# Adding both halves-sums of a second chunk per tile on VectorE, with the folding's product moved to ScalarE

### What does this kernel compute?

```python
row, col = np.triu_indices(33, k=1)
inner = x[:, row] * x[:, col]                                    # 528 pairs x 128
fm = relu(einsum('bpd,ad->bpa', inner, attn_W) + attn_b)
scores = einsum('ba,bpa->bp', gnn_feature, fm)
attn = softmax(scores, axis=1)
attn_output = einsum('bp,bpd->bd', attn, inner) * 100.0
z = concatenate([gnn_feature, attn_output], axis=1)
h = relu(concatenate([z, gnn], axis=1) @ W_top1 + b_top1)
h = relu(h @ W_top2 + b_top2)
y = h @ W_top3
```

### Which lines change?

Chunks 3 and 5 of each tile now get the third sum, and `score` skips one of its two matmuls per step in both. The third sum is issued three steps behind, directly behind the products of the next step, ahead of that step's `add_halves`. Of the folding, VectorE makes the inverse of the sum one step earlier than before, ScalarE the product (an activation with a scale, ahead of the fourth step's relus in the tile's second chunk), and VectorE the wrapped part in the third chunk.

```diff
-ONE_SUM = 5
+PAIRS_BEHIND = 3
+ONE_SUMS = (3, 5)
...
-        FOLD_STEPS = 3
+        FOLD_STEPS = 2
...
+            def begin_fold(t):
+
+                positive(act, w_stored, 16 * t)
+                act.wait_ge(fold_step, FOLD_STEPS * (t + 1))
+                act.activation(folded[:], skew_read[:, 0:FM, 1:F], ACT.Copy, scale=inv_sum100[:, 0:1]
+                               ).then_inc(fold_begun, 1)
...
                     if n % CHUNKS == 1 and n > 1 and j < 2:
                         exp(n // CHUNKS - 1, j)
+                    if n % CHUNKS == 1 and n > 1 and j == 3:
+                        begin_fold(n // CHUNKS - 1)
                     relu(R * n + j, n, n % 2, j)
...
+                if n == L1:
+                    begin_fold(TILES - 1)
...
-            def fold(t):
-
+            def invert_sum(t):
 
                 dve.wait_ge(exp_ready, 2 * t + 2)
                 dve.tensor_scalar(sum100th[:], row_sum[:, 0:1], row_sum[:, 1:2], 0.01, ALU.add, ALU.mult
                                   ).then_inc(fold_step, 1)
                 dve.wait_ge(fold_step, FOLD_STEPS * t + 1)
                 dve.reciprocal(inv_sum100[:], sum100th[:]).then_inc(fold_step, 1)
-                positive(dve, w_stored, 16 * t)
-                dve.wait_ge(fold_step, FOLD_STEPS * t + 2)
-                dve.tensor_scalar(folded[:], skew_read[:, 0:FM, 1:F], inv_sum100[:, 0:1], None, ALU.mult
-                                  ).then_inc(fold_step, 1)
-                dve.wait_ge(fold_step, FOLD_STEPS * t + 3)
+
+            def fold_wrapped(t):
+
+                dve.wait_ge(fold_begun, t + 1)
                 wrapped = skew_read[:, F - SHIFTS:F, F:FX].rearrange("p k i -> p i k")
...
                         multiply(STEPS * t + m, m, parity, j)
+                        behind = m - PAIRS_BEHIND
+                        if behind // R in ONE_SUMS:
+                            add_pairs(STEPS * t + behind, t, behind // R % 2, behind % R, behind // R)
                         if j == 0:
                             place_signs(n, k)
                         if softmax and k == 1 and j == 0:
                             find_max(t - 1)
+                        if wrap and k == 0 and j == 0:
+                            fold_wrapped(t - 1)
                         if type(t) is not int or t > 0 or type(c) is not int or m >= SUM_BEHIND:
-                            s, old_k, old_j = STEPS * t + m - SUM_BEHIND, k if j >= SUM_BEHIND else 1 - k, (j - SUM_BEHIND) % R
-                            add_halves(s, old_k, old_j)
-                            if (m - SUM_BEHIND) // R == ONE_SUM:
-                                add_pairs(s, t, old_k, old_j)
-                        if softmax and k == 1 and j == 3:
-                            fold(t - 1)
+                            add_halves(STEPS * t + m - SUM_BEHIND, k if j >= SUM_BEHIND else 1 - k, (j - SUM_BEHIND) % R)
+                        if softmax and k == 1 and j == 2:
+                            invert_sum(t - 1)
...
-                two_chunks(t, parity, 2, mixes[1])
+                two_chunks(t, parity, 2, mixes[1], wrap=later)
...
-                one_sum = n % CHUNKS == ONE_SUM
+                one_sum = n % CHUNKS in ONE_SUMS
                 if one_sum:
-                    pe.wait_ge(crossed, R * (n // CHUNKS + 1))
+                    pe.wait_ge(crossed, R * (len(ONE_SUMS) * (n // CHUNKS) + ONE_SUMS.index(n % CHUNKS) + 1))
```

More of the change, by code:

```diff
@@ L181, in build @@
         g_shift = sb("g_shift", [P, B // 2])
-        g_cross = sb("g_cross", [P, R * TILES])
+        g_cross = sb("g_cross", [P, len(ONE_SUMS), R * TILES])
         ids_sb = sb("ids_sb", [P, IDS + TILES + 2], I32)
@@ L267, in build @@
         fold_step = sem("fold_step")
+        fold_begun = sem("fold_begun")
         folded_ready = sem("folded_ready")
@@ L563, in _ @@
             of_tile = g_sign[:].rearrange("p (t s j) -> p j t s", t=TILES, j=PAIRED)
[L564 to L567, removed]
+            for i, c in enumerate(ONE_SUMS):
+                of_one = of_tile[:, :, :, R * c:R * (c + 1)]
+                dve.tensor_tensor(g_cross[:, i].rearrange("p (t s) -> p t s", t=TILES), of_one[:, 0], of_one[:, 1],
+                                  ALU.mult).then_inc(g_step, 1)
+            dve.wait_ge(g_step, G_STEPS + len(ONE_SUMS))
             def multiply(s, m, tile_parity, parity):
@@ L597, in add_halves, with add_pairs @@
                                              op0=ALU.mult, op1=ALU.add).then_inc(sum_ready, 1)
-            def add_pairs(s, t, k, j):
+            def add_pairs(s, t, k, j, c):
                 first, second = [high[:, high_slot(k, j), pair] for pair in range(PAIRED)]
                 dve.wait_ge(sum_ready, SLOTS + PAIRED * (s + 1))
-                dve.scalar_tensor_tensor(out=second, in0=first, scalar=g_cross[:, bass.ds(R * t + j, 1)], in1=second,
+                dve.scalar_tensor_tensor(out=second, in0=first, scalar=g_cross[:, ONE_SUMS.index(c), bass.ds(R * t + j, 1)], in1=second,
                                          op0=ALU.mult, op1=ALU.add).then_inc(crossed, 1)
@@ L646, in finish_mix, with two_chunks @@
                 dve.tensor_reduce(out, mixed[:], AX.X, ALU.add).then_inc(ao_ready, 2)
-            def two_chunks(t, parity, c, mixes, softmax=False):
+            def two_chunks(t, parity, c, mixes, softmax=False, wrap=False):
                 for k in range(2):
@@ L692, in _ @@
                 if n == L1 - 1:
-                    fold(TILES - 1)
+                    invert_sum(TILES - 1)
+                    fold_wrapped(TILES - 1)
                 for u in late_mixes(n):
```

### Where does the old version spend its time?

One profiled execution on the slowest core, in us unless ns is written; L12 is line 12 of the kernel. 1 busy time (PEld: TensorE's weight loads), 2 busy tenths in 40 slices (PEclk: granted clock), 3 DMA queues, 4 the chain that ended last, 5 costly groups with the idle time before them and its releaser, 6 DMA issues.

```text
span 2242.8 us, 94282 instructions
## 1 busy us (share of the span) xinstructions
PE 2222.9 (99%) x41952; PEld 1327.4 (59%) x41952; DVE 2136.8 (95%) x1987; ACT 1725.8 (77%) x2379; POOL 1070.2 (48%) x536
## 2 busy tenths in 40 slices
PE   8999999999999999999999999999999999999998
PEld 4555565565555655555566665655555565655654
DVE  7899999999999999999999999999999999999983
ACT  6777877877877777877877877777877877877772
POOL 8844444545436436445545446546444555446000
PEclk9999999999999999999999999999999999999999
DMA  5112121121211212121121212212122121211103
GB/s 176 56 41 64 55 68 45 52 71 46 75 40 58 72 42 69 56 58 56 51 60 58 73 36 61 73 35 76 53 58 60 51 59 58 70 41 54 50 30 95
DMA packets 125739, 134.67 MB, mean 60 GB/s; under 512 B 79744, under 2 KB 80400, under 8 KB 124688
## 3 DMA queue, kind: packets, MB, share of 16 engines
q1 hardware_dynamic: 108432, 93.96, 14.2%
q0 software_dynamic: 16896, 34.64, 6.1%
HBM read 83.44 MB, written 45.10 MB: 57 GB/s over the span
## 4 chain that ended last, share of the span: by engine, by line
PE 99%; ACT 0%; DVE 0%; DMA 0%; issue 0%; SPq 0%; DVEq 0%
PE raw L761 81%; PE scores L777 10%; PE raw L732 3%; PE raw L714 2%; PE raw L844 1%; PE raw L815 1%; PE raw L840 0%; ACT products L511 0%; DMA high<-in_gnn_t 0%; PE scores L732 0%; ACT high L432 0%; DVE products L690 0%; DVE mixed L642 0%; PE raw L719 0%; DVE high L595 0%
## 5 line engine op out<-in xcount | busy, mean ns | idle before, releaser
L761 PE MATMUL raw<-products,attn_wt 128*32 128x264 f32 x32768 | 1846.8, 386 | 0.5 <-ACT high L432 0.3
L761 PEld LDWEIGHTS raw<-products,attn_wt 128*32 128x32 f32 x32768 | 1078.3, 110 | 744.8 <-issue 3.9
L381 POOL DMA_INDIRECT x_turn<-in_tables,ids_sb x512 | 1046.2, 2043 | 779.4 <-PE raw L714 634.7
L576 DVE TENSOR_TENSOR products<-xt 128x2112 f32<-128x2112 f32 x512 | 1203.1, 2350 | 5.4 <-issue 5.4
L432 ACT ACTIVATE low<-raw,small_sb 128x528 f32<-128x528 f32 x1024 | 717.8, 701 | 290.7 <-PE raw L761 259.9
L432 ACT ACTIVATE high<-raw,g_shift,g_size 128x528 f32<-128x528 f32 x1024 | 810.9, 792 | 143.9 <-PE raw L761 47.0
L595 DVE SCALAR_TENSOR_TENSOR high<-low,g_low,high 128x528 f32<-128x528 f32 x1024 | 741.0, 761 | 32.0 <-ACT high L432 30.6
L777 PE MATMUL scores<-high,sign_col 128*32 128x264 f32 x3840 | 238.8, 388 | 1.8 <-DVE high L595 1.8
L777 PEld LDWEIGHTS scores<-high,sign_col 128*32 128x32 f32 x3840 | 119.5, 110 | 82.3 <-issue 2.3
L381 POOL DMA_INDIRECT x_last<-in_tables,ids_sb x16 | 18.4, 1149 | 220.9 <-PE raw L714 220.3
L646 DVE TENSOR_REDUCE ao<-mixed 128x1024 f32 (+1 forms) x64 | 78.2, 1222 | 8.6 <-DVE mixed L642 1.0
(11 more groups left out here) (52 smaller groups left out, 239.3 us busy)
## 6 DMA issues: line engine op xcount, KB each, us to landing
x_scratch<-x_turn SPq DMA_DIRECT2D x128, 256.0 KB, 3.6
x_mix<-x_scratch SPq DMA_DIRECT2D x128, 256.0 KB
x_turn<-in_tables,ids_sb POOLq DMA_INDIRECT x512
weights_scratch<-folded SPq DMA_DIRECT2D x16, 512.0 KB, 2.6
w_rows<-weights_scratch SPq DMA_DIRECT2D x64, 128.0 KB, 3.6
layer_scratch<-xt SPq DMA_DIRECT2D x1, 3072.0 KB, 13.7
high<-layer_scratch SPq DMA_DIRECT2D x2, 1024.0 KB, 6.2
high<-in_gnn_t SPq DMA_DIRECT2D x4, 256.0 KB, 5.3
```

What stands on the lines that cost most here:

```text
L381: return pool.indirect_dma_start(out, None, table, bass.IndirectOffsetOnAxis(ap=ids_sb[:, at:at + 1], axis=0))
L576: dve.tensor_tensor(products[parity][:].rearrange("p (q s i) -> p q s i", q=Q, i=F), left, right, ALU.mult).then_inc(products_ready, 1)
L761: last = pe.matmul(raw[UNITS * q:UNITS * (q + 1), at_ring + c, 0:HALF], attn_wt[:, UNITS * w:UNITS * (w + 1)], products[j][:, at:at + HALF ...
```

### How long did it take before?

| | |
|---|---|
| time, median of 3 runs | 2243.74 us (2242.79 to 2244.41) |
| the profiled execution | 2244.56 us, span 2242.8 us |
| TensorE busy | 2222.9 us (99%) |
| VectorE busy | 2136.8 us (95%) |
| ScalarE busy | 1725.8 us (77%) |
| GpSimd busy | 1070.2 us (48%) |
| granted TensorE clock | 1.0 throughout |

### Faster or slower?

New time over old: 1.0039, so close to no change.

The kernel after takes 2252.52 us (median of 6 runs, 2250.89 to 2253.7) against 2244.07 us for the kernel before: 1.0039 times the time before, 95% interval 1.0027 to 1.005. It is slower.

A forecast was written before the change was run, and what follows sets the result against it. VectorE was to replace TensorE as limit, its net 20.5 us of work filling 20.9 us of waits, leaving nearly all of TensorE's 15.9 us unrealised; the first two tiles might yield 1 to 2 us. Forecast 2,242 us, range 2,232 to 2,253.

The forecast's parts named there:

- Score matmuls: Score matmuls on TensorE: 256 of 3,840 records go at 62.2 ns each, 15.9 us off, 1.0 us a tile.
- VectorE would become the limit: VectorE, 293 to 2177 us: net 20.5 us more work, about 1,883.6 of 1,884 us, so it replaces TensorE as limit.
- the sums' waits: Added sums on VectorE: the 7.5 us they waited, mostly for the halves before them, should go with the three-step delay.
- The price of an added sum: Added sums on VectorE: 0.69 us each from start to next start, 38.6 us for 56 more.
- all of VectorE's old waits become work, and no new wait comes: VectorE's waits for ScalarE, 14.9 + 6.0 = 20.9 us, absorb the 20.5 us of net added work.
- its case for the other side: VectorE still waits, also for ScalarE's product; TensorE waits for products about 0.7 us a tile: 2,254 us; slower 0.25.

### Why was the prediction wrong?

**The main cause.** The kernel became slower because the change filled VectorE completely and at the same time gave it a new wait: for the folding's product on ScalarE, 0.6 to 1.3 us in each tile, 12.3 us over fourteen tiles. With the product and VectorE's wrapped part each issued one step earlier, and all else the same, the kernel takes 2236.31 us instead of 2252.52: 16.2 us less, and 0.9965 (0.9951 to 0.9979) times the kernel before. That run also takes away a second wait, TensorE's for the folded weights (below). What VectorE's wait costs by itself is shown where the product is early, the weights are early too, and VectorE asks for the product so soon that it has to wait: 24.1 us more of waiting made 24.5 us more of time. And with only the first of the step's two sums put ahead of the wrapped part, which covers most of the wait and brings the weights no earlier (the wrapped part ends 0.7 us behind the product in both kernels), the kernel takes 2242.45 us, 10.1 us less for 10.0 us less wait; some 3 us of this, though, came in the last tile, from TensorE's wait there.

**Score matmuls: right, but not collected.** The prediction took 256 of 3,840 matmul records away, 15.9 us of TensorE. They did go: 3,584 are left, and the group's busy time fell by 12.8 us.

**VectorE would become the limit: right, but its time was put too high.** The prediction added 38.6 us for 56 more sums, took away the product and the sums' waits, and came to 1,883.6 us for a stretch of 1,884, so that nearly nothing of TensorE's saving would be left. Freed of the new wait, the tile takes 134.36 us, 0.55 us less than the 134.91 before, against the 0.9 us a tile by which the score matmuls are shorter in that kernel (238.8 to 224.6 us in all), and VectorE is nearly full there (0.8 us idle a tile, 0.7 of them ahead of the reductions). The price of an added sum by its start-to-start distance, 0.69 us, was right (0.68), and the vanishing of the sums' own waits too. What the sum left out is that the other 64 sums of a tile also come closer together when they hardly wait any more: busy from start to start for 0.689 us each before and 0.679 after, 0.6 us a tile.

**The step that failed: all of VectorE's old waits become work, and no new wait comes.** The prediction said that VectorE "would need about 1,883.6 us for a stretch that took 1,884" and set the waits to zero. The old waits did go (20.9 us fell to 2.7 us), but the term for the new one was left at nought, and it measured 12.3 us in that stretch. The prediction named this wait, but only in its case for the other side, at 2,254 us, in which TensorE waits for products about 0.7 us a tile. That the kernel after came out near this figure is half luck: TensorE's waits for products measured 4.7 us in the fourteen tiles, and 7.8 us more stood ahead of the mixing matmuls, which that case did not have. The diff and the timeline before could have warned of the wait: the product is issued right behind the relu that VectorE's next sums wait for, so VectorE, which already ran close behind the relus, was bound to wait for a good part of the product's length, which measured 1.17 us.

**A second bound was not seen at all.** The prediction looked at the folding as work and not as the start of a round trip. The wrapped part ended about 3 us closer to the mixing matmuls than before (8.1 us ahead instead of about 11 us in one tile), and the weights have to go to DRAM and come back in that time. TensorE now waits ahead of the mixing matmuls, 8.5 us in all where it was 0.3, each time until 0.1 us after the last load of the weights landed. In the kernel after this bound lies just under VectorE's wait. With the first sum put ahead of the wrapped part, six of thirteen tiles became as short as with the folding earlier (134.2 us), so there it did not bind; in five others TensorE went on waiting 0.4 to 1.2 us ahead of the mixing. In the last tile of the kernel after it does bind: a wait of 2.01 us, a granted clock of 0.90 and 0.88 in the stretches of 8 us of that wait and behind it, and a tile 2.9 us longer than before. It binds as soon as VectorE is relieved without moving the folding forward: with the wrapped part behind both sums of its step the kernel takes 2257.0 us; with the second chunk's sums left out, 2253.91 us.

**What the parts of the change are worth.** The added sums with the folding left on VectorE change nothing, 2245.83 us, ratio 1.0008 (0.9999 to 1.0018): TensorE's saving is there, but VectorE's 135.10 us a tile set the pace. The move to ScalarE is worth 9.5 us more, but only if the product is issued early enough; where the change issued it, it cost 6.7 us.

**What stays open.** With the second chunk's sums left out, the tile grew by 0.64 us and the waits ahead of the mixing matmuls explain 0.47 us; the rest was not traced. No run took all of VectorE's wait away and left the weights exactly where the kernel after has them, so the 16.2 us are not split exactly between the two waits: 10.1 us went when most of VectorE's wait was covered, some 3 us of them in the last tile with TensorE's wait, and the other 6.1 us when what was left of both waits was removed. Why the weights took longer to come back in some tiles than in others (the last load landed 7.9 to 10.1 us after the wrapped part in the kernel after) was not traced either.

### What carries over to other kernels?

When work moves from a full engine to a free one, the place at which its result is asked for decides: price the wait as the helper's length minus what the full engine can do meanwhile, and put the request behind work that does not need it. A wait on an engine that is full counts in full (24.5 us of time for 24.1 us of wait here), and relieving that engine shows the next bound, here TensorE's wait for the weights. Follow a result that is moved to its last reader, here a trip through DRAM, before calling the move free.

### What did the runs show of the hardware?

The same product of 128x1024 fp32 elements by a value per partition took 0.754 us on VectorE in the kernel before and 1.17 us on ScalarE in the kernel after. The Trainium skill, "ScalarE: Activation LUTs", Rules for kernel authors, advises VectorE for a multiplication. The trace agrees on the length; yet with the product issued early, the kernel with it on ScalarE was 9.5 us faster, because VectorE had no time left and ScalarE had.

A lower clock of TensorE can follow a single wait. Stretches of the last tile of the kernel after (us, then busy times of PE, PEld, DVE, ACT and POOL with counts, the granted clock, the DMA share and GB/s):

```profile
2080.00:2088.00 8.00, 8.00 (x148) 4.57 (x144) 6.74 (x9) 7.30 (x11) 0.00 (x0) 1.00 0.28 86
2088.00:2096.00 8.00, 5.99 (x149) 3.84 (x141) 7.66 (x7) 4.98 (x9) 0.00 (x0) 0.90 0.70 115
2096.00:2104.00 8.00, 8.00 (x136) 4.09 (x129) 6.16 (x7) 4.76 (x7) 0.00 (x0) 0.88 0.19 69
2104.00:2112.00 8.00, 8.00 (x152) 4.31 (x148) 8.00 (x7) 6.71 (x10) 0.00 (x0) 1.00 0.02 4
```

TensorE had been busy without a gap, then idled for 2.01 us ahead of `mix` at 2092.95, and the granted clock averaged 0.90 and 0.88 in the stretches of that gap and behind it: the lower of its two levels, 1.2 GHz, for a part of each. After waits of up to 1.8 us it stayed at 1.00 (from 2180 to 2200 us of the same kernel), and after one of 2.47 us too (with the wrapped part behind the sums, from 326 to 346 us), while it fell behind 2.01 us here and behind the three waits of 2.8 to 2.9 us there. So the length of the gap alone did not decide it.
